# Second attention of a two-layer Flamingo block: query and key rows in two fp32r parts, two heads in the two row halves of TensorE

## The chip, the cores and the metric

One core of a Trainium2 chip runs the whole program in one launch. The metric is the device time of one execution in microseconds (us), the median over runs. Engines are called TensorE (PE in the profile, PEld for its weight loads), VectorE (DVE), ScalarE (ACT), GpSimd (POOL) and SyncE (SP, which issues most DMAs here).

## The reference, cut to what matters

Four batches of 256 tokens, width 256, pass two layers. Layer 0 is a quantised cross product with the context and a mixture of eight experts. Layer 1, in which the change lies, is an attention of the tokens to the 256 context rows and a routed low-rank map:

```python
def _L1_xattn_ref(hidden_states, memory_tokens, memory_mask, norm_w, wq, wk, wv, wo, wg):
    ...
    H, NH = 256, 16
    HD = H // NH
    scale = HD ** (-0.5)
    x = rmsnorm(hidden_states, norm_w)
    q = (x @ wq.T).reshape(B, L, NH, HD)
    k = (memory_tokens @ wk.T).reshape(B, M, NH, HD)
    v = (memory_tokens @ wv.T).reshape(B, M, NH, HD)
    attn = jnp.einsum('blhd,bmhd->bhlm', q, k) * scale
    attn = jnp.where(memory_mask[:, None, None, :], attn, -jnp.inf)
    attn = jax.nn.softmax(attn, axis=-1)
    attn = jnp.nan_to_num(attn, nan=0.0)
    out = jnp.einsum('bhlm,bmhd->blhd', attn, v).reshape(B, L, C)
    out = out @ wo.T
    gate = jax.nn.sigmoid(x @ wg.T)
    return gate * out
...
x = x + jnp.tanh(g_xattn[1]) * _L1_xattn_ref(_layernorm(x), ctx_2048, mask, ...)
```

A head has 16 channels, so a score is a product over 16 rows. Float32 precision is kept by splitting q and k into parts of fewer bits and summing the products of the parts.

## The kernel before, in words

The program has no planner: every engine runs a list of instructions written out by hand, and semaphores (names s_...) order them across engines. SyncE's list is one DMA queue, which is served in order.

*Up to the attention.* The first layer's experts fill about 83 to 247 us. Beside them GpSimd splits the keys into three bf16 parts (`key_parts(c)`, four operations for each half of the channels, after the rows of experts 1 and 2 are added). After the last expert's weights SyncE stores the parts in DRAM (`KP_d`), loads them back as packed rows (`Kp`: for each head 6 x 16 rows, the parts in the order of `K_PART`, a mask row and three rows of ones), then loads the layer's weights and the values (`v_rows`). GpSimd's `prepare()` waits for these values before it adds the last expert (`add(7)`), and after that SyncE reloads the residual rows X. From X come the norm, the transposes and, in three chunks of tiles (`CHUNKS`), the products for q; ScalarE writes the first bf16 part of each, VectorE the other two (L1347 to L1354). SyncE stores the parts and loads them back as packed rows `Qp`, first for batch 0 (two tiles), then for the other six tiles.

*The attention.* Both packed tensors have the rows on partitions: 96 rows of products and one for the mask (97, `ROWS_S`), with three more for the negated maximum of a query's scores (100, `ROWS_ST`). For each batch b the scores are made twice. `scores(b, n)` (TensorE, L1756), in 16 units of one tile of 128 queries and two heads, gives rows of queries from which VectorE takes the maximum (`max_unit`, L1365); units alternate between PSUM banks 0 and 1. The maxima are negated, split in three bf16 parts (`max_parts`, five operations), transposed by TensorE and copied (`max_copy`), and SyncE writes them into `Qp` (`max_rows(b)`). `scores_T(b, hp)` (L1777), for a pair of heads, gives the scores with keys on partitions, maxima already taken off, and ScalarE's Exp (L959) turns 128 x 1024 of them into `probs` (two buffers). `pv(b, hp)` (L1789) multiplies a pair's probabilities with the values, in float32, each head in its own 32 columns of the array (`psum[6][r:r + 32]`), and after every second pair ScalarE copies a chunk of four heads (`copy_chunk`, L979).

A pass of the loop `attention(b, u)` has eight steps, one a pair of heads. TensorE's list in a step is: `scores_T` of this pair, `pv` of the pair before, and units of scores for batch b + 1 (table `UNITS`: 4, 2, 2, 3, 5 and then none in steps 0 to 4). In between lies what remains of batch b - 1: in step 0 `gather_sums` (L1812, the softmax sums), in steps 2 and 3 `inverse_rows` (L1822, the inverted sums spread over rows), in step 4 the two halves of `out_product` (L1830), all float32 on 128 rows. VectorE inverts the sums in step 0 (`invert_sums`), normalises in steps 2 and 3 (`apply_inverses`, L1398) and applies the gate in step 5. Batch 0's scores run ahead of the loop, alternating with the gate's products. Batches 1 and 2 are the one turn of a loop instruction. In pass 3 there is no batch ahead; instead the weights of the last stage are transposed and split, one piece a step (`map_weights`).

*Waits around it.* TensorE starts pass 0 when the second load of packed queries is complete (`s_qpk[1]`). `scores_T` waits for the Exp two pairs back, `pv` for the Exp of its pair, and a unit of scores for the maximum two units back.

## Time and profile before

Three runs took 497.8 us (median), 496.37 and 499.35. The profiled execution took 495.91 us; its span, from the first to the last instruction, is 494.1 us, and the 1.8 us between them lie around the span.

| engine | busy us | share of span | instructions |
|---|---|---|---|
| TensorE, matmuls | 388.4 | 79% | 2524 |
| TensorE, weight loads | 312.8 | 63% | 2524 |
| VectorE | 302.3 | 61% | 610 |
| ScalarE | 232.5 | 47% | 408 |
| GpSimd | 150.3 | 30% | 144 |

The busy time of matmuls is modelled for their ends, so shares of TensorE are read with care; its pitch, from one matmul to the next in the chain of waits, is safer. The chain that ended last is 53% TensorE, 20% VectorE, 9% DMA and 6% "issue", which is time in which an engine waited for nothing that the profile shows. Of the DMA issues the page lists key_parts<-W as one of 1536 KB, W<-key_parts as six of 512 KB, query_parts<-W as three of 128 and three of 384 KB, and W<-query_parts as six of 128 and six of 384 KB. (W is the name under which most tensors of this program stand, since they lie in one large buffer.)

### The profile page before, as it was taken

To read this page: it belongs to the slowest core of one execution; us is meant where nothing else is said; L and a number is where in the kernel's file an instruction comes from. 1 tells how busy PE (TensorE), PEld (TensorE's weight loads), DVE (VectorE), ACT (ScalarE), POOL (GpSimd) and SP (SyncE) were. 2 spreads that over 40 slices of the span, in tenths; PEclk is the share of its full clock that TensorE was granted. 3 is DMA by queue.
4 is the path that set the end of the run, shared out by engine and by line. 5 is a ranking of instruction groups with operands and counts; after the bars stand their busy time and mean duration, and the time that the engine had idled before them with its cause. 6 is when DMAs were issued, how large, how long until landed. Compare 5 with 4: busy or idle time off the path is not lost.

```text
span 494.1 us, 6912 instructions
## 1 busy us (share of the span) xinstructions
PE 388.4 (79%) x2524; PEld 312.8 (63%) x2524; DVE 302.3 (61%) x610; ACT 232.5 (47%) x408; POOL 150.3 (30%) x144
## 2 busy tenths in 40 slices
PE   0836864799998999999905491888999898899995
PEld 0515753798987989889803271435545465698984
DVE  4997792565768867656307671557475543678872
ACT  2746310675765667655422312344333664284741
POOL 2035117025186861340640000000101002266664
PEclk9887566899999999999965887799999999999999
DMA  8960603108457374899932799900000000000000
GB/s 268 385 229 4 200 0 104 55 25 259 160 126 233 62 225 168 252 113 136 178 52 79 138 146 122 170 4 1 3 1 1 2 0 1 0 13 23 11 23 21
DMA packets 52013, 49.36 MB, mean 100 GB/s; under 512 B 19447, under 2 KB 44857, under 8 KB 51979
## 3 DMA queue, kind: packets, MB, share of 16 engines
q1 hardware_dynamic: 48267, 44.19, 37.0%
q0 software_dynamic: 3712, 4.72, 5.4%
q8 instruction: 20, 0.33, 0.3%
q14 instruction: 14, 0.11, 0.1%
HBM read 38.71 MB, written 10.10 MB: 99 GB/s over the span
## 4 chain that ended last, share of the span: by engine, by line
PE 53%; DVE 20%; DMA 9%; issue 6%; ACT 6%; POOL 4%; SPq 1%; POOLq 0%; ACTq 0%; DVEq 0%
PE PS L1802 6%; DMA residual_rows<-W,SM 4%; PE PS L1644 4%; PE PS L1646 4%; PE PS L1645 4%; DVE SM L1365 3%; PE PS L1766 3%; PE PS L1830 3%; PE PS L1785 2%; PE PS L1663 2%; PE PS L1665 2%; PE PS L1664 2%; DMA W<-in_ctx_dram 2%; PE PS L1931 2%; PE PS L1812 2%
## 5 line engine op out<-in xcount | busy, mean ns | idle before, releaser
L1644 PE MATMUL PS<-xT_high,w_high 128*128 128x288 f32 x224 | 67.6, 302 | 4.1 <-DVE SCR L1255 2.6
L1646 PE MATMUL PS<-xT_high,w_low 128*128 128x288 f32 x224 | 67.4, 301 | 0.0
L1645 PE MATMUL PS<-xT_low,w_high 128*128 128x288 f32 x224 | 67.3, 300 | 0.0
L1365 DVE TENSOR_REDUCE SM<-PS 128x2 f32<-128x512 f32 x64 | 40.7, 682 | 40.1 <-PE PS L1766 39.9
L640 POOL DMA_INDIRECT residual_rows<-W,SM x24 | 39.3, 1636 | 73.8 <-ACT W L860 55.1
L1156 DVE TENSOR_TENSOR w_low<-W,w_high 128x896 fp32r<-128x896 f32 x48 | 57.9, 1215 | 0.0
L959 ACT ACTIVATE W<-PS 128x1024 f32<-128x1024 f32 x32 | 32.6, 1027 | 51.0 <-PE PS L1785 50.5
L1255 DVE TENSOR_TENSOR SCR<-SCR,PS 128x288 f32<-128x288 f32 x56 | 25.3, 451 | 50.7 <-PE PS L1646 43.3
L1644 PEld LDWEIGHTS PS<-xT_high,w_high 128*128 128x128 f32 x224 | 43.4, 194 | 4.5 <-DVE SCR L1255 2.8
L787 ACT ACTIVATE w_high<-W 128x896 fp32r<-128x896 f32 x48 | 45.0, 947 | 0.0
L1645 PEld LDWEIGHTS PS<-xT_low,w_high 128*128 128x128 f32 x224 | 43.5, 194 | 0.0
L1646 PEld LDWEIGHTS PS<-xT_high,w_low 128*128 128x128 f32 x224 | 43.4, 194 | 0.0
L840 ACT ACTIVATE SCR<-PS 128x288 f32<-128x288 f32 x56 | 23.0, 411 | 38.5 <-PE PS L1646 38.0
L1766 PE MATMUL PS<-W 97*128 97x256 bf16 x128 | 22.7, 292 | 19.1 <-issue 9.2
L1802 PE MATMUL PS<-W 128*32 128x256 f32 x256 | 34.9, 392 | 2.2 <-ACT W L959 2.0
L1663 PE MATMUL PS<-hT_high,w_high 128*128 128x288 f32 x112 | 34.4, 307 | 0.3 <-DVE hT_low L1259 0.3
L1259 DVE TENSOR_TENSOR hT_low<-SCR,hT_high 128x288 fp32r<-128x288 f32 x56 | 29.0, 519 | 8.2 <-ACT hT_high L846 8.2
L846 ACT ACTIVATE hT_high<-SCR 128x288 fp32r<-128x288 f32 x56 | 24.8, 443 | 18.4 <-DVE SCR L1255 15.6
L1664 PE MATMUL PS<-hT_low,w_high 128*128 128x288 f32 x112 | 33.0, 295 | 0.0
L1665 PE MATMUL PS<-hT_high,w_low 128*128 128x288 f32 x112 | 33.0, 295 | 0.0
L1766 PEld LDWEIGHTS PS<-W 97*128 97x128 bf16 x128 | 10.3, 101 | 33.5 <-issue 20.4
L631 POOL DMA_INDIRECT SCR<-xn_rows,SM x24 | 23.6, 983 | 25.9 <-PE PS L1627 13.9
(275 smaller groups left out, 867.0 us busy)
## 6 DMA issues: line engine op xcount, KB each, us to landing
W<-in_L_ffn_w_dram SPq DMA_DIRECT2D x24, 896.0 KB, 8.3
W<-key_parts SPq DMA_DIRECT2D x6, 512.0 KB
W<-query_parts SPq DMA_DIRECT2D x6, 384.0 KB, 13.1
key_parts<-W SPq DMA_DIRECT2D x1, 1536.0 KB, 14.9
query_parts<-W SPq DMA_DIRECT2D x3, 384.0 KB, 3.7
X<-in_x_dram SPq DMA_DIRECT2D x2, 512.0 KB, 4.0
W<-in_ctx_dram SPq DMA_DIRECT2D x1, 1024.0 KB, 8.8
residual_rows<-X SPq DMA_DIRECT2D x1, 1024.0 KB, 4.5
```

Source lines behind the costliest of these rows:

```text
L640: nc.gpsimd.indirect_dma_start(ACC_d[:, :], bass.IndirectOffsetOnAxis(ap=sc_i[0:n, col:col + 1], axis=0), ys[e % 2][0:n, c, :], None, comp ...
L787: nc.scalar.activation(w_hi[e % 2][:, part], wt(e)[:, part], ACT.Copy).then_inc(s_whi, 1)
L1156: nc.vector.tensor_tensor(w_lo[e % RAW][:, part], wt(e)[:, part], w_hi[e % 2][:, part].bitcast(F32), ALU.subtract).then_inc(s_wlo, 1)
L1365: nc.vector.tensor_reduce(mx[:, lt, 2 * hp:2 * hp + 2], psum[n % 2].rearrange("p (g m) -> p g m", g=2), AX_X, ALU.max).then_inc(s_mx, 1)
L1644: nc.tensor.matmul(dst, hi[:, block], xT_hi[e % 2][:, k, :], start=(k == 0), stop=False)
L1645: nc.tensor.matmul(dst, hi[:, block], xT_lo[e % 2][:, k, :], start=False, stop=False)
L1646: last = nc.tensor.matmul(dst, lo[:, block], xT_hi[e % 2][:, k, :], start=False, stop=(k == KD - 1))
L1663: nc.tensor.matmul(dst, hi[:, block], hT_hi[:, u, :], start=(j == 0), stop=False)
L1664: nc.tensor.matmul(dst, hi[:, block], hT_lo[:, u, :], start=False, stop=False)
L1665: last = nc.tensor.matmul(dst, lo[:, block], hT_hi[:, u, :], start=False, stop=(j == JF - 1))
L1766: last = nc.tensor.matmul(psum[n % 2][:, i * S:(i + 1) * S], Qp[0:ROWS_S, h, bass.ds(b * S + lt * P, P)], Kp[0:ROWS_S, h, bass.ds(b * S, S ...
L1802: last = nc.tensor.matmul(psum[6][r:r + 32, 0:S], v_wide[:, m, h, :], probs[hp % 2][:, i, m, :], start=(m == 0), stop=(m == TB - 1))
```

## The change

Queries and keys are split into two fp32r parts instead of three bf16 parts. With three products of parts (high with high, high with low, low with high) a head has 48 rows, with the mask row 49 and with two rows for the maximum 51. Two heads of a pair lie one below the other, the even one from partition 0 and the odd one from partition 64, and their matmuls take the two row halves of TensorE, writing to two PSUM banks. `scores` makes a whole pair (two heads, two tiles) in one group, `pv` a quarter of the heads (four heads, four column groups) in one group after every second step; `probs` has four buffers. Scores run four pairs ahead: four pairs of batch 1 before pass 0, and then one pair in each step, at its end (`pair_ahead`). The parts are stored, loaded and packed as float32; the maxima are copied as two fp32r parts out of a float32 transpose. Loops over batches are written out on TensorE, VectorE and ScalarE.

```diff
-UNITS = [([0, 1], [2, 3]), ([4, 5], []), ([6, 7], []), ([8, 9, 10], []), ([11, 12], [13, 14, 15]), ([], []), ([], []), ([], [])]
-LAST_UNITS = 4
+AHEAD = 4
...
+NP = NH // 2
+Q_PART = (0, 0, 1)
+K_PART = (0, 1, 0)
+ROWS_QK = 3 * HD
+ROWS_S, ROWS_ST = ROWS_QK + 1, ROWS_QK + 3
+ROW_HALF = P // 2
...
+def pair_ahead(b, hp):
+    return (b + 1, AHEAD + hp) if hp < NP - AHEAD else (b + 2, hp - AHEAD)
...
-            sp.dma_start(KP_d.rearrange("j (c p) t -> p (j c) t", p=P),
-                         k_parts.rearrange("p j (c t) -> p (j c) t", c=KD)).then_inc(s_kpst, 16)
-            sp.wait_ge(s_kpst, 16)
+            for j in range(2):
+                sp.dma_start(KP_d[j].rearrange("(c p) t -> p c t", p=P), k_halves[j]).then_inc(s_kpst, 16)
+            sp.wait_ge(s_kpst, 32)
...
             for n, j in enumerate(K_PART):
-                sp.dma_start(Kp[n * HD:(n + 1) * HD, :, :], KP_d[j].rearrange("(h d) t -> d h t", d=HD)).then_inc(s_kp, 16)
-            sp.dma_start(Kp[ROWS_QK:ROWS_S, :, :], ROW_d[0:1, :].unsqueeze(1).to_broadcast([1, NH, B * S])).then_inc(s_kp, 16)
-            sp.dma_start(Kp[ROWS_S:ROWS_ST, :, :], ROW_d[1:2, :].unsqueeze(1).to_broadcast([3, NH, B * S])).then_inc(s_kp, 16)
+                for i in range(2):
+                    sp.dma_start(rows_of(Kp, i, n * HD, (n + 1) * HD), KP_d[j].rearrange("(h i d) t -> i d h t", i=2, d=HD)[i]).then_inc(s_kp, 16)
+            for i in range(2):
+                sp.dma_start(rows_of(Kp, i, ROWS_QK, ROWS_S), ROW_d[0:1, :].unsqueeze(1).to_broadcast([1, NP, B * S])).then_inc(s_kp, 16)
+                sp.dma_start(rows_of(Kp, i, ROWS_S, ROWS_ST), ROW_d[1:2, :].unsqueeze(1).to_broadcast([2, NP, B * S])).then_inc(s_kp, 16)
...
             for h, (tiles, made) in enumerate(((FIRST, 2), (OTHERS, 6))):
...
+                for j in range(2):
+                    sp.dma_start(QP_d[j].rearrange("(c p) t -> p c t", p=P)[:, :, part], q_halves[j][:, :, part]).then_inc(s_qst[h], 16)
+                sp.wait_ge(s_qst[h], 32)
                 for n, j in enumerate(Q_PART):
-                    sp.dma_start(Qp[n * HD:(n + 1) * HD, :, part], QP_d[j].rearrange("(h d) t -> d h t", d=HD)[:, :, part]).then_inc(s_qpk[h], 16)
+                    for i in range(2):
+                        sp.dma_start(rows_of(Qp, i, n * HD, (n + 1) * HD)[:, :, part],
+                                     QP_d[j].rearrange("(h i d) t -> i d h t", i=2, d=HD)[i][:, :, part]).then_inc(s_qpk[h], 16)
             def max_rows(b):
                 sp.wait_ge(s_nmc, b + 1)
-                for j in range(3):
-                    sp.dma_start(Qp[ROWS_S + j:ROWS_S + j + 1, :, bass.ds(b * S, S)], mT[j * NH:(j + 1) * NH, :]).then_inc(s_nmd, 16)
+                for j in range(2):
+                    for i in range(2):
+                        sp.dma_start(rows_of(Qp, i, ROWS_S + j, ROWS_S + j + 1)[:, :, bass.ds(b * S, S)], mT[i * NP:(i + 1) * NP, j, :].bitcast(F32)).then_inc(s_nmd, 16)
...
             pool.wait_ge(s_kvTc, 2)
+            pool.wait_ge(s_kvT, 2)
+            pool.wait_ge(s_scc, 2)
...
+                link(nc.gpsimd.tensor_copy(k_high[:, half], k32[:, half]))
+                nc.gpsimd.tensor_tensor(k_low[:, half], k32[:, half], k_high[:, half].bitcast(F32), ALU.subtract).then_inc(s_kpart, 1)
...
-                    if not isinstance(g, int) or g >= 2:
-                        act.wait_ge(s_PV, g - 1)
+                    if hp % 2 == 0 and (not isinstance(b, int) or g >= 4):
+                        act.wait_ge(s_PV, b * 4 + hp // 2 - 1)
...
-                    nc.scalar.activation(probs[hp % 2].rearrange("p g m l -> p (g m l)"), PS[:, v * BANK:(v + 2) * BANK], ACT.Exp).then_inc(s_pt, 1)
+                    nc.scalar.activation(probs[hp % 4].rearrange("p g m l -> p (g m l)"), PS[:, v * BANK:(v + 2) * BANK], ACT.Exp).then_inc(s_pt, 1)
                     if hp % 2 == 0 and hp:
...
-                    link(nc.vector.scalar_tensor_tensor(rest, psum[Q_BANK[i] + c][:, 0:n], ATT_SCALE, q_parts[:, 0, part], ALU.mult, ALU.subtract))
-                    link(nc.vector.tensor_copy(q_parts[:, 1, part], rest))
-                    nc.vector.tensor_tensor(q_parts[:, 2, part], rest, q_parts[:, 1, part], ALU.subtract).then_inc(s_qp, 1)
+                    nc.vector.scalar_tensor_tensor(q_parts[:, 1, part], psum[Q_BANK[i] + c][:, 0:n], ATT_SCALE, q_parts[:, 0, part].bitcast(F32),
+                                                   ALU.mult, ALU.subtract).then_inc(s_qp, 1)
...
+            def max_pair(b, hp):
+                for i in range(2):
+                    v.wait_ge(s_S, b * 16 + 2 * hp + i + 1)
+                    nc.vector.tensor_reduce(mx[:, :, i * NP + hp], psum[i].rearrange("p (t m) -> p t m", t=TB), AX_X, ALU.max).then_inc(s_mx, 1)
             def max_parts(b):
...
+                nc.vector.tensor_scalar(mneg, mx, -1.0, NO_KEY, ALU.mult, ALU.min).then_inc(s_nm, 1)
             def max_copy(b):
                 v.wait_ge(s_nmp, b + 1)
-                if not isinstance(b, int) or b:
-                    v.wait_ge(s_nmd, 48 * b)
-                nc.vector.tensor_copy(mT[0:3 * NH, :], psbf[0][0:3 * NH, 0:S]).then_inc(s_nmc, 1)
+                if b:
+                    v.wait_ge(s_nmd, 64 * b)
+                nc.vector.tensor_copy(mT[0:NH, 0, :], psum[0][0:NH, 0:S]).then_inc(chain, 1)
+                v.wait_ge(chain, b + 1)
+                nc.vector.tensor_tensor(mT[0:NH, 1, :], psum[0][0:NH, 0:S], mT[0:NH, 0, :].bitcast(F32), ALU.subtract).then_inc(s_nmc, 1)
...
-            def attention(b, u, ahead=True):
...
+            def attention(b, u):
+                ahead = b + 1 < B
                 for hp in range(8):
-                    if before and hp in (2, 3):
+                    if b and hp in (2, 3):
                         apply_inverses(b - 1, hp - 2, 1 - u)
...
-                    if before and hp == 0:
+                    if ahead and hp == AHEAD:
+                        max_copy(b + 1)
+                    if pair_ahead(b, hp)[0] < B:
+                        max_pair(*pair_ahead(b, hp))
+                    if b and hp == 0:
                         invert_sums(b - 1)
...
-                    if ahead and hp == LAST_UNITS:
+                    if ahead and hp == AHEAD - 1:
                         max_parts(b + 1)
-                    if ahead and hp == LAST_UNITS + 1:
-                        max_copy(b + 1)
...
-                    if before and hp == 5:
+                    if b and hp == 5:
...
-            for n in range(16):
-                max_unit(0, n)
+            for hp in range(NP):
+                max_pair(0, hp)
             max_parts(0)
             max_copy(0)
+            for hp in range(AHEAD):
+                max_pair(1, hp)
...
+            for b in range(B):
+                attention(b, b % 2)
...
+            def scores(b, hp):
+                g = b * 16 + 2 * hp
+                for lt in range(TB):
+                    for i in range(2):
+                        if lt == 0:
+                            if g >= 2:
+                                pe.wait_ge(s_mx, g - 1 + i)
+                            if hp == 0 and i == 0 and b:
+                                pe.wait_ge(s_nmc, b)
+                        rows = slice(i * ROW_HALF, i * ROW_HALF + ROWS_S)
+                        last = nc.tensor.matmul(psum[i][:, lt * S:(lt + 1) * S], Qp[rows, hp, b * S + lt * P:b * S + (lt + 1) * P],
+                                                Kp[rows, hp, b * S:(b + 1) * S], start=True, stop=True)
+                        if lt == TB - 1:
+                            last.then_inc(s_S, 1)
             def max_transposes(b):
                 pe.wait_ge(s_nm, b + 1)
-                pe.sem_inc(s_alone, 1)
                 for lt in range(TB):
-                    last = nc.tensor.transpose(psbf[0][0:3 * NH, lt * P:(lt + 1) * P], mparts[:, lt, :, :].rearrange("p j h -> p (j h)"), ident_bf[:, :])
+                    last = nc.tensor.transpose(psum[0][0:NH, lt * P:(lt + 1) * P], mneg[:, lt, :], ident[:, :])
...
             def scores_T(b, hp):
                 g = b * 8 + hp
-                if not isinstance(g, int) or g >= 2:
+                if g >= 2:
                     pe.wait_ge(s_pt, g - 1)
...
+                for m in range(TB):
+                    for i in range(2):
+                        rows = slice(i * ROW_HALF, i * ROW_HALF + ROWS_ST)
+                        last = nc.tensor.matmul(psum[2 + 2 * (hp % 2) + i][:, m * S:(m + 1) * S], Kp[rows, hp, b * S + m * P:b * S + (m + 1) * P],
+                                                Qp[rows, hp, b * S:(b + 1) * S], start=True, stop=True)
...
+            def pv(b, c):
+                pe.wait_ge(s_pt, b * 8 + 2 * c + 2)
...
-                if hp % 2 == 0 and (not isinstance(b, int) or b * 4 + c >= 1):
+                if not isinstance(b, int) or b * 4 + c >= 1:
                     pe.wait_ge(s_A, b * 4 + c)
...
+                for m in range(TB):
+                    for i in range(HC):
+                        r = 32 * i
+                        last = nc.tensor.matmul(psum[6][r:r + 32, 0:S], v_wide[:, m, c * HC + i, :],
+                                                probs[(2 * c + i // 2) % 4][:, i % 2, m, :], start=(m == 0), stop=(m == TB - 1))
...
-            def attention(b, u, ahead=True):
...
+            def attention(b, u):
+                ahead = b + 1 < B
                 for hp in range(8):
...
                     if hp == 0:
...
+                        if b:
                             gather_sums(b - 1, 1 - u)
...
-                        pe.wait_ge(s_nmd, 48 * (b + 1))
+                        pe.wait_ge(s_nmd, 64 * (b + 1))
                     scores_T(b, hp)
-                    if before and hp in (2, 3):
+                    if b and hp in (2, 3):
                         inverse_rows(b - 1, hp - 2)
...
+                    if hp and hp % 2 == 0:
+                        pv(b, hp // 2 - 1)
+                    if b and hp == 4:
+                        out_product(b - 1, 1 - u, 0)
+                    if ahead and hp == AHEAD:
                         max_transposes(b + 1)
+                    if b and hp == 4:
+                        out_product(b - 1, 1 - u, 1)
+                    if pair_ahead(b, hp)[0] < B:
+                        scores(*pair_ahead(b, hp))
...
+                pv(b, 3)
+            pe.wait_ge(s_kp, 16 * (2 * len(K_PART) + 6))
+            pe.wait_ge(s_qpk[0], 16 * 2 * len(Q_PART))
+            for hp in range(NP):
+                scores(0, hp)
+                if hp == 0:
+                    pe.wait_ge(s_qp, 4)
+                gate(hp)
             max_transposes(0)
...
-            pe.wait_ge(s_qpk[1], 16 * 6)
+            pe.wait_ge(s_qpk[1], 16 * 2 * len(Q_PART))
             pe.wait_ge(s_spread, 1)
...
+            for hp in range(AHEAD):
+                scores(1, hp)
+            for b in range(B):
+                attention(b, b % 2)
...
```

## Rows read from the trace of the kernel before

**Rows 1.** Busy table by stage: length, busy PE PEld DVE ACT POOL, clock, DMA.

```profile
299.00:309.30 10.30, 1.10 (x11) 0.89 (x10) 0.28 (x1) 2.37 (x3) 0.00 (x0) 0.65 1.12 132
...
332.40:358.70 26.30, 23.88 (x163) 13.73 (x162) 15.46 (x28) 9.60 (x12) 1.90 (x3) 1.00 0.01 2
358.70:385.00 26.30, 23.39 (x160) 13.43 (x159) 15.34 (x27) 9.60 (x12) 1.89 (x3) 1.00 0.01 2
```

**Rows 2.** Chain of waits in pass 1: start us, us, what.

```profile
341.41 0.86 PE PS L1822 x4
...
343.63 0.70 DVE SM L1365
...
344.38 0.39 PE PS L1766 x2
344.77 0.44 PE PS L1785 x4
345.21 0.99 PE PS L1802 x8
346.20 1.92 PE PS L1830 x8
...
348.56 1.73 PE PS L1830 x8
```

**Rows 3.** Timeline of SyncE's queue: start us, us, engine, line, operation, count.

```profile
129.83 0.89 SPq L444 DMA_DIRECT2D W<-in_L_ffn_w_dram  x2
...
149.43 0.89 SPq L444 DMA_DIRECT2D W<-in_L_ffn_w_dram  x2
...
170.48 0.90 SPq L444 DMA_DIRECT2D W<-in_L_ffn_w_dram  x2
...
281.38 1.55 SPq L511 DMA_DIRECT2D query_parts<-W  x3
...
286.50 2.80 SPq L515 DMA_DIRECT2D W<-query_parts  x6
```

**Rows 4.** Busy table by stage, two stretches of transfers; last columns DMA share, GB/s.

```profile
288.00:306.00 18.00, 10.62 (x62) 7.48 (x60) 9.56 (x20) 4.76 (x7) 0.00 (x0) 0.88 1.12 121
281.40:286.20 4.80, 2.05 (x7) 1.67 (x8) 1.98 (x5) 0.00 (x0) 0.00 (x0) 0.52 1.00 271
```

**Rows 5.** Timeline, GpSimd and VectorE, in expert 2.

```profile
144.32 1.08 DVE L1156 TENSOR_TENSOR w_low<-W,w_high 128x896 fp32r<-128x896 f32 x1
...
146.38 2.24 POOL L621 TENSOR_TENSOR W<-W 128x1024 f32<-128x1024 f32 x1
...
146.90 2.67 DVE L1156 TENSOR_TENSOR w_low<-W,w_high 128x896 fp32r<-128x896 f32 x1
```

**Rows 6.** Timeline of GpSimd; in brackets the idle time before and its releaser.

```profile
249.33 0.61 POOL L645 COPY W<-W 128x512 f32<-128x512 f32 x1 [2.66 <-DMA W<-values]
```

**Rows 7.** Instructions of two lines: count, ns min/median/max, first and last start, forms.

```profile
L1353 DVE CAST W<-W x6: 293/294/426, 271.0 to 280.2; 128x256 bf16<-128x256 f32 x4, 128x512 bf16<-128x512 f32 x2
...
L1354 DVE TENSOR_TENSOR W<-W x6: 424/426/693, 271.3 to 280.7; 128x256 bf16<-128x256 f32 x4, 128x512 bf16<-128x512 f32 x2
```

**Rows 8.** Chain of waits, last stage, fp32r products.

```profile
419.24 0.32 PE PS L1961
419.56 0.12 PE PS L1962
```

**Rows 9.** Groups by line and shape, 332.4 to 358.7: busy, mean ns; idle before.

```profile
L1365 DVE TENSOR_REDUCE SM<-PS 128x2 f32<-128x512 f32 x17 | 10.8, 680 | 13.1 <-PE PS L1766 13.1
...
L1812 PE MATMUL PS<-SCR,sum_cols 128*16 128x256 f32 x8 | 1.9, 380 | 0.0
...
L1392 DVE RECIPROCAL W<-W 16x256 f32<-16x256 f32 x1 | 1.7, 1742 | 0.0
...
L1398 DVE TENSOR_TENSOR SCR<-SCR,PS 128x512 f32<-128x512 f32 x2 | 1.4, 686 | 0.6 <-PE PS L1822 0.6
...
L1390 DVE TENSOR_SCALAR W<-PS 16x256 f32<-16x256 f32 x1 | 0.4, 412 | 0.8 <-PE PS L1812 0.8
```

## What the change is expected to do to the time

> **What bounds the kernel now.** I read the busy table by stage first, then the chain of waits, then the groups of one pass, then the transfers. The change lies in the second attention, the four passes (one per batch) from 309.3 to 417 us; the reader is to see in the stage table [rows 1] that TensorE is busy 23.9 and 23.4 of 26.3 us in passes 1 and 2, VectorE 15.4, ScalarE 9.6, and that ahead of the passes TensorE idles almost all of 299.0 to 309.3. In the chain [rows 2] nearly every piece of a pass is TensorE: 0.11 us a matmul for the bf16 scores (four in 0.44), 0.99 for the values of one head pair, 1.73 to 1.92 for half an output product; VectorE comes in only where a reduction holds back the scores (0.70). So inside a pass TensorE's order is the limit. Ahead of it the limit is a transfer: the second load of packed queries, issued from 286.50 [rows 3], is 6 x 384 KB = 2.36 MB; at the 121 GB/s of [rows 4] that is 19.5 us, which ends the idle stretch at 309.3.
>
> **Term 1, the expert stage: 0 us (-3 to +4).** The key split on GpSimd loses two of four operations in each of two experts. Two rows [rows 5] show what they cost VectorE: GpSimd's 2.24 us difference runs while VectorE's difference for the weights takes 2.67 instead of 1.08. The experts that hold them last 21.05 us from load to load (149.43 to 170.48) against 19.60 for the one before (129.83 to 149.43) [rows 3]: 1.45 lost, twice. The copy and difference that stay are the first two; the last two push VectorE past its slack. I take 1.7 back of the 2.9 (bounds 0 and 2.9). Against it: the store of keys grows from 1.5 to 2.0 MB; at the 271 GB/s of the only stretch with such a store [rows 4] that is 1.9 us, behind an expert's load; I take 1.5. The packed keys are 3 MB as before, and the mask and one rows grow from 128 to 192 KB: 0.5 us at 121 GB/s (0 to 2, as all of it goes to few partitions). SyncE issues ten transfers of keys and rows for eight, 0.47 each (six in 2.80, [rows 3]), and GpSimd meets two more waits ahead of the mask row, on the transposed and the scaled context, work of the first stage that is long over; both stand beside slower things. All the transfers are one queue, and its last member, the values, is what GpSimd waits for at 249.33 (2.66 us) [rows 6] before it adds the last expert and the rows can be reloaded. Sum -1.7 + 1.5 + 0.5 = +0.3, called 0.
>
> **Term 2, the query path: -1.1.** Of the three VectorE operations per chunk only the first stays. In the last chunk that leaves out a conversion of 0.43 and a difference of 0.69 with their links [rows 7], so the second store starts at about 280.1 instead of 281.38 [rows 3]. There are two stores instead of three but 1.57 MB instead of 1.18; against the 5.1 us from store to load now I take 5.3, since the first load's end moves out of their way. The load then starts 1.1 earlier. It has the same six transfers of 384 KB to 16 partitions each, in runs of 3 KB instead of 1.5 KB; the same rate, so its end moves by -1.1 (bounds -3 and +1). Batch 0's scores and maxima, which stand beside it, end before TensorE's idle stretch begins at 299.0 [rows 1]; still hidden.
>
> **Prices inside a pass.** An fp32r matmul of 256 columns has a pitch of 0.12 us, and 0.32 as the first one after a matmul on another number of rows: 0.20 for a change of shape [rows 8]. No row shows two row halves at work. Side by side a group of four (two heads, two tiles) takes 2 x 0.12 = 0.24; one after the other 0.48, against 0.44 in bf16 now. I take 0.24, as the values, whose pairs sit in two column groups, take 0.99 for what costs 1.73 on all columns [rows 2], so groups do overlap; the other end is a rival. A quarter of values (four heads in four column groups) I take at the 0.99 of a pair: bounds 0.99 and 1.98. Every score group beside a 128-row product now pays 0.20 that it didn't pay. Reductions 0.68 each, two per pair; inverses 0.41 + 1.74; normalising 0.69 a half; gather 1.90; spreading 0.86 [rows 9]. The maxima's chain becomes one operation, the transposes and two copies; I keep it near its present two microseconds, 1.5 of it uncovered.
>
> The Trainium skill, page "TensorE: Matmul & The Clock Gate", section "Part 3: Packing small matmuls", has four row tiles at 3.07 times one, not four; by that share a group would take 0.31, and the sum would be about 3 us smaller. No run here shows it; my column row above has 1.75 of 2.
>
> **Term 3, passes 1 and 2: -2.3 and -4.3.** The new order has one handshake per step: one group of scores into two banks, two reductions, and the next group can't complete until the second of them is done. Such a step lasts 1.36 + 0.5 = 1.86 (0.05 and 0.39 from a reduction over TensorE to the next in [rows 2]). Pass 1 from the first reduction of step 0: reductions to 1.4, inverses to 3.6 (they stand behind the pair in VectorE's queue), spreading to 4.6, first half normalised at 5.65, values 0 meanwhile to 5.6, scores 2 to 6.1, reductions to 7.6, second half to 8.35, reductions to 9.7. TensorE in step 4: scores 8.3, values 1 to 9.4, half the output to 11.35, transposes 11.6, second half 13.35, scores 13.8. Then three handshake steps: reductions end at 15.3, 17.2, 19.3 (the gate's product falls in the last), scores 7 at 19.75, values 3 to 20.8, ScalarE's copy 21.4, gather 23.25, scores 24.0. So 24.0 instead of 26.3: TensorE gives up 4.0 on values and 3.2 on scores, and gets 4.9 back in changes of shape and in waits for VectorE, which is what is late next. Pass 2 has no scores ahead in steps 4 to 7, so the three handshakes go: after 13.35 the Exps and values 2 and 3 end at 18.8 and the gather starts at 19.45, 2.0 earlier: 22.0 instead of 26.3.
>
> **Term 4, pass 0 and pass 3: +1.0 and -0.5.** Four score groups of batch 1 now stand alone ahead of pass 0: the first takes 0.45, eleven handshakes of 1.86 follow to the end of the pass, the maxima's chain adds 1.5 and the last values and their copy 1.2: 23.6 from the start to the first gather, where it now takes 23.1; +0.5 more because the clock is low there (the granted clock of 299.0 to 309.3 is 0.65, mostly the lower of its two levels, 1.2 GHz, after TensorE stood idle [rows 1]) and the lone groups give it little to do. Pass 3 never had scores ahead; its first half is held by ScalarE (its Exps and the weight copies for the last stage), which the change leaves alone; in steps 5 to 7 a step of 2.02 loses about 0.2.
>
> The loops written out cost nothing: they ran once. The fourth transfer of maxima per batch lands more than a step before it is wanted (max copied at 12.8 of 24). Everything after 417 is untouched.
>
> **Sum.** 0 - 1.1 + 1.0 - 2.3 - 4.3 - 0.5 = -7.2: span 494.1 to 486.9, execution 495.91 to 488.7. The profiled execution is 1.9 under the median of the runs; on the median 497.8 the forecast is 490.6.
>
> **Rivals.**
> The row halves don't overlap: a group takes 0.48, 0.24 more. On the path are about 12 groups in pass 0, 14 in pass 1, 9 in pass 2, 5 in pass 3: 40 x 0.24 = 9.6, so +2.4: 500.2. It decides from 0.42 a group, the price of bf16 now. For it: no row has a row half at work. Against: the column groups overlap. 14%.
>
> The handshakes eat it: if VectorE's turn costs 0.8 instead of 0.5, 12 + 6 + 2 steps add 6: 496.6, no change. For it: one pair of banks where two units alternated; and VectorE's idle time in a pass is now ended almost wholly by such scores [rows 9]. 15%.
>
> The two halves load side by side: then the 19.5 us of packed queries halve, pass 0 starts when the first maxima are done (about 299.5, near the start of the idle stretch of [rows 1]: -9.7 instead of -1.1), and the keys' queue shortens by some 3: 479. Against it: now too one transfer goes to rows 0 to 15 and the next to 16 to 31, and they keep to 121 GB/s. 9%. The rule behind it is in the Trainium skill, "SBUF — State Buffer", section "Door 1: The DMA port swizzle": partitions 64 and up have ports of their own.
>
> The forecast itself: 62%, its own range 485 to 495.
>
> **How the numbers follow.** What a measurement of this kernel can tell from no change is about 0.5%, 2.5 us. Faster: the forecast but for its edge, the loads, and a part of the second rival: 0.72. Same: 0.14. Slower: 0.14. The range 481 to 499 leaves out the double-rate loads and the worse half of the first rival.
>
> **What will show it.** Right: score groups with a pitch near 0.06 us a matmul; four groups of 0.99 for the values of a pass where there were eight; gathers 24 and 22 us apart; VectorE's reductions ended mostly by TensorE scores in steps 5 to 7; packed queries still at about 120 GB/s and pass 0 near 308. Wrong: a group at 0.4 or more, a pass over 26, a stage of experts that ends more than 4 us off 257.7.

## The result: slower by 2%, and the profile after

The changed kernel took 507.24 us (median of four, 505.26 to 509.42) against 497.09 before (493.58 to 499.35): ratio 1.0205, 95% interval 1.017 to 1.024. The forecast was 490.6 with a range up to 499. Span 505.1 instead of 494.1, 11.0 us more. The mean granted clock of TensorE over the span is 0.854 where it was 0.909.

The busy table by stage, kernel after; first TensorE's wait for the packed queries, then passes 0 to 3, each pass but the first from gather to gather (columns as in [rows 1]):

```profile
302.55:310.47 7.92, 0.00 (x0) 0.03 (x1) 0.00 (x0) 1.28 (x1) 0.00 (x0) 0.72 1.05 142
310.47:340.88 30.41, 25.40 (x146) 14.18 (x146) 16.48 (x27) 9.73 (x12) 0.26 (x1) 0.50 0.51 62
...
340.88:367.69 26.81, 22.68 (x162) 13.31 (x163) 15.08 (x24) 9.62 (x12) 1.89 (x3) 0.82 0.01 2
367.69:394.04 26.35, 21.73 (x146) 12.10 (x146) 10.11 (x16) 9.51 (x12) 1.89 (x3) 0.76 0.01 2
394.04:424.08 30.04, 25.74 (x168) 15.46 (x169) 14.24 (x25) 19.35 (x28) 2.42 (x4) 0.82 0.00 1
```

The same stretches of the kernel before (its passes 1 and 2 are in [rows 1]):

```profile
309.29:332.42 23.13, 20.29 (x135) 9.62 (x135) 11.47 (x23) 9.59 (x12) 0.27 (x1) 0.86 0.70 86
...
385.00:413.08 28.08, 24.69 (x168) 15.34 (x168) 14.23 (x25) 19.49 (x28) 2.40 (x4) 1.00 0.00 1
```

The column before the DMA share is the granted clock, a mean of the two levels: 0.50 is 1.2 GHz throughout, 1.00 is 2.4 GHz. Before, passes 1 to 3 ran at 1.00 throughout. After, pass 0 runs wholly at 1.2 GHz and the others at 0.76 to 0.82. So pass 0 is 7.28 us longer, passes 1 to 3 are +0.53, +0.05 and +1.96. The start of pass 0 is 1.18 later (310.47 for 309.29), and what follows the passes takes 81.0 in both. 1.18 + 7.28 + 0.53 + 0.05 + 1.96 = 11.0.

The chain of waits, kernel after: a turn of pass 0, a quarter of values there, the first gather, and a quarter and two score groups in pass 1 at the high clock (columns as in [rows 2]):

```profile
315.21 0.70 DVE SM L1384
315.92 0.04 issue
315.96 0.58 PE PS L1776
316.54 0.02 issue
316.56 0.60 PE PS L1776 x2
317.15 0.02 issue
317.18 0.70 DVE SM L1384
...
321.78 1.86 PE PS L1809 x16
...
340.88 3.25 PE PS L1819 x8
...
355.13 0.24 PE PS L1795 x2
355.37 1.01 PE PS L1809 x16
```

The unit prices of the forecast hold at the high clock: a score group 0.24 (the profile merges four matmuls into "x2" where two are side by side), a quarter 1.01, as the 0.24 and 0.99 taken. At the low clock the quarter costs 1.86, and the turn between TensorE and VectorE 1.97 (315.21 to 317.18), of which TensorE has 1.18. In the rows of pass 1, `L1776` is the score line, and VectorE's reductions are unchanged but for their idle time:

```profile
L1384 DVE TENSOR_REDUCE SM<-PS 128x2 f32<-128x512 f32 x16 | 10.2, 680 | 9.4 <-PE PS L1776 9.4
L1776 PE MATMUL PS<-k_packed,q_packed 49*128 49x256 f32 x32 | 5.4, 354 | 2.3 <-DVE SM L1384 2.3
```

680 ns each, as in [rows 9]; their idle time before them is 9.4 where it was 13.1.

### The profile page after: what moved, and what is told of

Read it like the earlier page. It is cut to its first block, busy times and chain, and to the rows that moved or that the text cites. A ratio compares the mean times of both kernels' runs of the same rounds, so it can differ in the third digit from the quotient of the medians.

```text
span 505.1 us, 6865 instructions
## 1 busy us (share of the span) xinstructions
PE 396.6 (79%) x2524; PEld 318.2 (63%) x2524; DVE 292.1 (58%) x586; ACT 232.4 (46%) x408; POOL 144.2 (29%) x140
## 4 chain that ended last, share of the span: by engine, by line
PE 56%; DVE 19%; issue 7%; DMA 6%; ACT 6%; POOL 4%; SPq 1%; POOLq 0%; ACTq 0%; DVEq 0%
PE PS L1776 5%; PE PS L1655 4%; PE PS L1653 4%; PE PS L1654 4%; PE PS L1809 4%; PE PS L1837 3%; DVE SM L1384 3%; PE PS L1672 3%; PE PS L1819 2%; PE PS L1674 2%; PE PS L1673 2%; PE PS L1829 2%; PE PS L1760 2%; PE PS L1929 2%; PE PS L1636 2%
## 5 line engine op out<-in xcount | busy, mean ns | idle before, releaser
L1176 DVE TENSOR_TENSOR w_low<-W,w_high 128x896 fp32r<-128x896 f32 x48 | 55.3, 1160 | 0.0
L1776 PE MATMUL PS<-k_packed,q_packed 49*128 49x256 f32 x128 | 28.3, 426 | 20.3 <-issue 9.1
L863 ACT ACTIVATE SCR<-PS 128x288 f32<-128x288 f32 x56 | 23.1, 412 | 41.7 <-PE PS L1655 41.1
L1776 PEld LDWEIGHTS PS<-k_packed,q_packed 49*128 49x128 f32 x128 | 16.9, 243 | 36.2 <-issue 19.6
L1279 DVE TENSOR_TENSOR hT_low<-SCR,hT_high 128x288 fp32r<-128x288 f32 x56 | 27.0, 482 | 8.2 <-ACT hT_high L869 8.2
L668 POOL COPY W<-W 128x512 f32 (+1 forms) x4 | 2.4, 612 | 91.8 <-PE PS L1809 89.7
```

Of the source, the lines that this page charges most:

```text
L1176: nc.vector.tensor_tensor(w_lo[e % RAW][:, part], wt(e)[:, part], w_hi[e % 2][:, part].bitcast(F32), ALU.subtract).then_inc(s_wlo, 1)
L1776: last = nc.tensor.matmul(psum[i][:, lt * S:(lt + 1) * S], Qp[rows, hp, b * S + lt * P:b * S + (lt + 1) * P], Kp[rows, hp, b * S:(b + 1) * ...
```

## The experiments

The theories: **A**, the passes lose because TensorE's clock falls; **B**, they lose to the turns between TensorE and VectorE, whatever the clock.

**Work for nothing in the gaps (e5).** TensorE gets 128x128 float32 products of the identity wherever it waited.

```diff
+            def keep_busy(n, bank=6):
+                for _ in range(n):
+                    nc.tensor.matmul(psum[bank][:, S:S + P], ident[:, :], ident[:, :], start=True, stop=True)
...
+                    if b == 0 and (hp % 2 or hp == AHEAD):
+                        keep_busy(3 if hp == AHEAD else 2, 7)
+                    if b and hp in (5, 7):
+                        pe.wait_ge(s_A, b * 4 + (hp - 1) // 2)
+                        keep_busy(2)
                     if pair_ahead(b, hp)[0] < B:
                         scores(*pair_ahead(b, hp))
+                    if b and hp == 1:
+                        keep_busy(5)
...
+            keep_busy(32)
             pe.wait_ge(s_qpk[1], 16 * 2 * len(Q_PART))
...
                 scores(1, hp)
+                keep_busy(5 if hp < AHEAD - 1 else 0, 7)
```

> The changed kernel with extra 128x128 float32 products of the identity, whose results nobody reads, in TensorE's gaps: 32 ahead of pass 0, 5 behind each of three lone score groups, 2 or 3 in the waiting steps of pass 0, 5 behind step 1 and 2 in steps 5 and 7 of the other passes. Theory A (the gaps lower the clock, and the low clock is the loss): the clock stays near 1.0 from 290 to 390, pass 0 (first score group to first gather) 24.5 instead of 30.4, the next two 25 and 24 instead of 26.8 and 26.4, 495 us. Theory B (the turns between TensorE and VectorE set the passes at either clock): 504 to 512.

Measured: 491.08 us (490.12 to 492.66), ratio to before 0.987 [0.984, 0.991]. Its passes in the busy table:

```profile
308.63:335.20 26.57, 25.09 (x198) 17.32 (x198) 16.48 (x27) 9.73 (x12) 0.26 (x1) 0.81 0.61 76
335.20:358.32 23.12, 21.51 (x180) 14.15 (x180) 15.08 (x24) 9.62 (x12) 1.89 (x3) 1.00 0.01 2
358.32:379.74 21.42, 19.70 (x164) 12.66 (x164) 10.10 (x16) 9.62 (x12) 1.90 (x3) 1.00 0.01 2
379.74:406.92 27.18, 22.97 (x187) 15.55 (x187) 14.28 (x25) 19.61 (x28) 2.42 (x4) 1.00 0.00 1
```

More work (pass 1 has 180 matmuls recorded for 162), and 16 us less. B falls. Passes 1 and 2 take 23.1 and 21.4, close to the 24.0 and 22.0 of the forecast, as soon as the clock is 1.00.

**Only ahead of pass 0 (e2).** Of the edit above, the 32 products in the wait for queries alone.

```diff
+            keep_busy(32)
             pe.wait_ge(s_qpk[1], 16 * 2 * len(Q_PART))
```

> Only the 32 products ahead of pass 0, in the stretch in which TensorE waits for the packed queries. Theory A (the gaps inside the passes lower the clock): pass 0 starts at 2.4 GHz, falls again within the lone score groups, and gains 1 to 2.5 us: 505. Rival A2 (the idle stretch ahead of pass 0 alone puts the clock down and the pass only fails to raise it): the clock stays high through pass 0, which takes about 24 instead of 30.4: 500.

Measured: median 505.1 of ten, but from 496.4 to 506.8, three of them under 499; those three have a mean clock of 0.88 to 0.89 over the span, the other seven 0.86 to 0.87. The profiled one, at 506.37, has a clock of 1.00 up to the first lone score groups and 0.50 from there:

```profile
307.50:311.00 3.50, 3.50 (x34) 3.50 (x33) 0.00 (x0) 0.00 (x0) 0.00 (x0) 1.00 1.03 300
311.00:314.30 3.30, 1.78 (x13) 1.05 (x11) 1.88 (x3) 0.00 (x0) 0.00 (x0) 1.00 1.52 175
314.30:318.00 3.70, 2.93 (x12) 1.99 (x12) 2.34 (x5) 0.00 (x0) 0.00 (x0) 0.50 1.02 73
```

So the idle stretch ahead of pass 0 isn't the cause by itself: after a stretch in which TensorE was busy 1.78 of 3.30 us the clock is low again. A2 fails for most executions and may hold for a few.

**The same time filled with thinner products (e9).** As e5, but the filling is fp32r, 49 rows in one row half, 256 columns, two for each product of the identity.

```diff
-                for _ in range(n):
-                    nc.tensor.matmul(psum[bank][:, S:S + P], ident[:, :], ident[:, :], start=True, stop=True)
+                for _ in range(2 * n):
+                    nc.tensor.matmul(psum[bank][:, S:2 * S], Kp[0:ROWS_S, 0, 0:P], Kp[0:ROWS_S, 0, 0:S], start=True, stop=True)
```

> As e5 (the changed kernel with extra products in TensorE's gaps), but the extra products are of the attention's own kind: fp32r, 49 rows in one row half, 256 columns, two of them (0.24 us) for each 128x128 float32 product of the identity (0.22 us); nobody reads them. Theory A (gaps): time filled is time filled, the clock stays up as in e5, 491 (488 to 494). Rival A3 (it is the half-filled array, not the gaps, that brought the clock down): the clock stays at 1.2 GHz through most of pass 0 and in stretches of the others, 502 to 510.

Measured: 502.12 (495.09 to 505.05, ten runs). In the busy table, two stretches of its wait for queries, in which TensorE does nothing but these products:

```profile
302.50:305.90 3.40, 3.40 (x28) 3.40 (x29) 0.00 (x0) 1.13 (x1) 0.00 (x0) 0.99 1.03 119
305.90:309.30 3.40, 3.40 (x18) 3.40 (x17) 0.00 (x0) 0.00 (x0) 0.00 (x0) 0.50 1.04 152
```

And from its chain of waits, these products as one piece:

```profile
302.48 10.90 PE PS L1767 x62
```

TensorE is busy without a gap, and the clock falls from 1 to 0.50 all the same; with the identity's products in the same place (e2) it stayed at 1.00. So being busy was not enough: A3 holds there, and "gaps" alone, as theory A had it, is too narrow. The type by itself isn't it either: the experts multiply fp32r parts on 128 rows in the same kernels, and the granted clock of the changed kernel from 90 to 240 us is 0.99. The time of e9 says less than its clock, since these products last until 313.37, and pass 0 starts only then (310.47 in the changed kernel). In passes 1 to 3 of e9, where gathers, spreading and output products of 128 rows stand among the thin ones, the clock was 1.00, 0.92 and 1.00 and the passes 23.0, 22.6 and 27.2. Pass 0 has no such products. The change's own scores are the same kind (49 and 51 rows, though in both halves); how its loss divides between thin products and gaps, and which of rows, row half and columns tells, was not separated, since no two free PSUM banks were left for filling both halves.

**Head-major score groups (e3).** Both tiles of the even head, then both of the odd one.

```diff
-                for lt in range(TB):
-                    for i in range(2):
+                for i in range(2):
+                    for lt in range(TB):
```

> Only the order of a score group is changed: both tiles of the even head, then both of the odd one, so that the even head's products run while VectorE reduces the odd head of the group before. Where a step now is reduction, reduction, TensorE (1.97 us at the low clock, 1.75 at the high one), VectorE's two reductions should follow each other without a gap: 1.4 to 1.5 a step. Theory B (turns): 17 such steps at 0.4 to 0.5 less, 7 to 8 us: 499.5. Theory A (clock): the steps get shorter too, but the clock stays at 1.2 GHz where it does now, the values and output products at that clock are then what is late, and 3 to 5 us are gained: 503.

Measured: 503.99 (498.62 to 505.63), 3.2 under the changed kernel; pass 0 28.86 at 0.50. The turns of pass 0 do get shorter; what that is worth at the high clock, e7 and e12 tell.

**Values by pairs (e10).** The 16 matmuls of a quarter in another order, one pair of column groups and then the other.

```diff
-                for m in range(TB):
-                    for i in range(HC):
+                for m, i in [(m, i) for h in range(2) for m in range(TB) for i in (2 * h, 2 * h + 1)]:
```

> One part of the change half undone: the values of a quarter go as two pairs of column groups again, the second pair behind the first, so that a quarter should take about 1.5 us at 2.4 GHz instead of 1.0, in 16 places: 8 us more work for TensorE and no gap filled on purpose. By the sum at a fixed clock it costs up to 8: 512 to 515. Theory A (gaps lower the clock): the longer values fill part of the gaps, the time at the low clock falls from 68 us to 30 to 55, and most of the cost comes back: 503 to 509.

Measured: 502.15 (497.38 to 505.56, ten runs). The test did not do what it was made for. A quarter in its chain of waits, at either clock:

```profile
320.98 1.88 PE PS L1808 x16
...
347.93 1.01 PE PS L1808 x16
```

A quarter costs what it cost (1.86 and 1.01). The starts in the trace fit this: in either order the sixteen start four at a time, 0.21 to 0.24 us apart (355.31, 355.55, 355.77, 355.98 in the changed kernel; 347.86, 348.10, 348.32, 348.54 in e10). In the kernel before, whose list has both tiles of one head behind each other, they start two at a time, at the same distance. So e10 changed which heads are neighbours, not how many instructions run side by side, and its expectation of 1.5 was wrong. It is the changed kernel with TensorE's work in another order, and its 497 to 506 tell how far one instruction mix spreads when the clock falls at other moments. Differences of 3 to 5 us among kernels with a falling clock (e3 too) say little about what an edit itself costs.

**Two queues for the packed queries (e4; e8 in the kernel before).** ScalarE issues three of the six second loads.

```diff
-                    for i in range(2):
+                    for i in range(2 - h):
...
+            part = slice(OTHERS[0] * P, (OTHERS[-1] + 1) * P)
+            act.wait_ge(s_qst[1], 32)
+            for n, j in enumerate(Q_PART):
+                act.dma_start(rows_of(Qp, 1, n * HD, (n + 1) * HD)[:, :, part],
+                              QP_d[j].rearrange("(h i d) t -> i d h t", i=2, d=HD)[1][:, :, part]).then_inc(s_qpk[1], 16)
```

> Of the six second loads of packed queries the three for the odd heads (partitions from 64 up) are issued by ScalarE on its own queue, beside SyncE's three for the even heads (partitions 0 to 47). If the two halves of the partitions have their own way in, 23.4 us from the first issue to TensorE's restart become 13 to 15, and pass 0 then waits for the first maxima: restart near 304 instead of 310.5, 501 us. If the 16 DMA engines are what is full (their busy share is 1.04 in this stretch), nothing changes: restart at 310.5, 507.

In the kernel before, e8:

```diff
-                for n, j in enumerate(Q_PART):
+                for n, j in list(enumerate(Q_PART))[0:6 - 3 * h]:
...
+            for n, j in list(enumerate(Q_PART))[3:6]:
+                act.dma_start(Qp[n * HD:(n + 1) * HD, :, part], QP_d[j].rearrange("(h d) t -> d h t", d=HD)[:, :, part]).then_inc(s_qpk[1], 16)
```

> The kernel before the change, with three of its six second loads of packed queries (partitions 48 to 95) issued by ScalarE on its own queue. If two queues serve the packed rows side by side whatever the layout, TensorE restarts near 303 instead of 309.3 and the kernel takes 491 to 492. If only the partitions from 64 up have their own way in, one of the three pairs still meets in one half (16 to 31 beside 64 to 79 and 32 to 47 beside 80 to 95 part, 0 to 15 beside 48 to 63 don't): restart near 305, 493 to 494.

Measured: e4 499.4 (493.81 to 502.45), pass 0 from 304.86; e8 491.64, ratio 0.9875 [0.984, 0.991], pass 0 from 304.59. The stretch 288 to 300 of the changed kernel, of e4 and of e8, in this order (last column GB/s):

```profile
288.00:300.00 12.00, 11.72 (x52) 7.31 (x50) 8.52 (x15) 2.03 (x4) 0.00 (x0) 0.96 1.04 125
```
```profile
288.00:300.00 12.00, 11.99 (x43) 7.34 (x41) 6.57 (x11) 3.08 (x4) 0.00 (x0) 0.66 1.02 173
```
```profile
288.00:300.00 12.00, 10.22 (x59) 7.03 (x57) 8.94 (x18) 3.94 (x6) 0.00 (x0) 0.97 1.02 166
```

The busy share of the DMA engines is 1.0 in all three, yet two queues carry 1.3 to 1.4 times as much. It was no proof of a full path. e8 came out at the time expected of two queues "whatever the layout" (491 to 492), but its start lies nearer to the 305 of the other case than to 303; two of the three transfers on its second queue go to partitions from 64 up. Its first pair decides more: partitions 0 to 15 beside 48 to 63, both below 64, in the stretch

```profile
288.50:291.50 3.00, 2.92 (x19) 2.05 (x18) 2.58 (x4) 1.91 (x3) 0.00 (x0) 0.98 0.92 198
```

In the same stretch e4, with 0 to 15 beside 64 to 79, moves 195 GB/s. So the second queue tells, and a place in the other half isn't needed for it. (The Trainium skill, "SBUF — State Buffer", section "Door 1: The DMA port swizzle", on which the third rival leant, gives partitions 64 and up ports of their own; that these made the gain, the two runs don't show.) In the middle of the loads both fall to 115 to 117 GB/s (293 to 296 in e8, 292 to 295 in e4); why is open.

**Combinations (e6, e7, e11, e12).** e6 is e4 and e3; e7 adds the products of e5 but those ahead of pass 0; e12 is e4 and e5's products, nine ahead of pass 0, without e3; e11 is e8 with 18 such products ahead of pass 0 in the kernel before. What is new in e12 and in e11:

```diff
+            keep_busy(9)
             pe.wait_ge(s_qpk[1], 16 * 2 * len(Q_PART))
```
```diff
+            keep_busy(18)
             pe.wait_ge(s_qpk[1], 16 * 6)
```

> The two queues for the packed queries and the head-major score groups together. If the two gains just add (the queue moves the start of pass 0 by -5.6 us, the order shortens the steps), the time is 496 (507.2 - 7.8 - 3.5 by the medians of the runs with one of them). By theory A the shorter idle stretch and the shorter steps also leave fewer gaps: less time at the low clock than in either alone, 491 to 494. By theory B no more than the sum.

> Both edits and the extra products in the gaps of the passes (none ahead of pass 0). Theory A: clock 1.0 through the passes, pass 0 about 24, the next ones 24 and 22.5, 486 to 490 us, faster than the kernel before the change. Theory B: the extra products only lengthen TensorE's list: 494 to 500.

> The kernel before the change, with two queues for its packed queries as in e8 (491.6) and 18 extra products ahead of pass 0. It is the fair partner of e7 (486.5). Theory A: its passes had no gaps, so only its first low stretch (10 us at 1.2 GHz, of which some 7 in pass 0) can go: 489 to 490. If the change is worth at a full clock what the forecast had (7 us), e7 or e12 lies 3 to 6 under this one.

> e7 without the head-major order (score groups again by tile, both row halves side by side), with 9 extra products ahead of pass 0. With the clock up, the order's worth is the turn: 1.75 a step against 1.4 to 1.5, 11 steps of pass 0 and 3 of pass 1 on the path: 14 x 0.3 = 4 us. Theory B for the turns: 490 to 491; if the order's worth in e3 came only through the clock, 486 to 487 as in e7.

| run | us (range) | ratio to before, 95% |
|---|---|---|
| e6 | 498.29 (495.52 to 501.49) | 1.002 [0.999, 1.005] |
| e7 | 486.51 (484.11 to 489.90) | 0.978 [0.973, 0.984] |
| e11 | 491.74 (491.27 to 492.20) | 0.988 [0.984, 0.992] |
| e12 | 483.78 (481.78 to 485.44) | 0.973 [0.968, 0.978] |

e6 is a miss for theory A, which had 491 to 494: the shorter steps lifted the clock in passes 1 and 3 only (0.50, 0.91, 0.76 and 0.92), and not even the plain sum of e3 and e4 (496) was reached. e11 missed its 489 to 490, though its pass 0 is at the full clock and 1.8 shorter than in the kernel before (21.33 for 23.13; its gathers are at 326.64, 352.94, 379.18 and 407.26):

```profile
305.31:326.64 21.33, 17.66 (x136) 8.78 (x134) 11.42 (x23) 9.58 (x12) 0.31 (x1) 1.00 0.71 85
```

e12 beats both kernels. Its passes, and a turn in pass 0 from its chain of waits:

```profile
302.58:326.08 23.50, 21.24 (x200) 15.07 (x199) 16.49 (x27) 9.73 (x12) 0.26 (x1) 1.00 0.73 103
326.08:349.20 23.12, 21.50 (x181) 14.16 (x181) 15.07 (x24) 9.62 (x12) 1.89 (x3) 1.00 0.01 3
349.20:370.63 21.43, 19.71 (x165) 12.68 (x165) 10.10 (x16) 9.62 (x12) 1.90 (x3) 1.00 0.01 2
370.63:397.80 27.17, 22.98 (x187) 15.55 (x187) 14.28 (x25) 19.62 (x28) 2.42 (x4) 1.00 0.00 1
```
```profile
308.52 1.30 DVE SM L1390 x2
309.82 0.04 issue
309.87 0.51 PE PS L1786 x2
310.38 1.28 DVE SM L1390 x2
```

At 2.4 GHz the turn is 1.86 (308.52 to 310.38), the forecast's very number. e12 is 8.0 under e11, its partner without the change, where the forecast had 7.2: about that is what the change is worth at a full clock. The profiled pair (spans 480.0 and 489.4) has 9.4, in these parts: pass 0 starts 2.7 earlier and is 2.2 longer, passes 1 to 3 are 3.2, 4.8 and 0.9 shorter, and the rest is the same. The signs are the forecast's, the sizes are not, and e12 ran at two levels (481.8 and 482.3, 485.2 and 485.4): that 8.0 lies so close to 7.2 is partly luck. e7's passes 1 and 2 take 23.0 and 21.4 (gathers at 330.57, 353.60 and 375.02), those of e12 23.1 and 21.4: at the high clock the order of e3 is worth nothing there. Of the 4 us expected of it, these passes were to give 0.9 (three steps of 0.3), pass 0 the rest; e7's pass 0, 25.4, is no fair pair, since e12 alone has products ahead of it.

**The rows of the keys behind the values (e13, one execution).** The four transfers of mask and one rows are issued after the values.

```diff
-            for i in range(2):
-                sp.dma_start(rows_of(Kp, i, ROWS_QK, ROWS_S), ...
-                sp.dma_start(rows_of(Kp, i, ROWS_S, ROWS_ST), ...
...
             sp.dma_start(v_rows.rearrange("p (t d) -> p t d", d=D), ...
+            for i in range(2):
+                sp.dma_start(rows_of(Kp, i, ROWS_QK, ROWS_S), ...
+                sp.dma_start(rows_of(Kp, i, ROWS_S, ROWS_ST), ...
```

> The four transfers of mask and one rows of the keys go behind the layer's weights and the values in SyncE's queue. From the issue of the packed keys to GpSimd's first copy after the values the kernel before took 41.35 us and the changed one 43.43. If the rows (192 KB to few partitions) are the 2.1 us more, GpSimd's copy comes 41 to 42 us after the issue; if the 3 MB of packed keys themselves load slower in their new layout, it stays at 43 to 44. The whole time moves by 2 us at most, less than one look can tell.

Measured: issue at 206.18, GpSimd's copy at 246.50, with no wait for the values any more, 40.3 after the issue. So the copy came 3.1 earlier than the changed kernel's 43.43. The values themselves landed 32.3 after their issue at 210.55, so 36.7 after the issue of the keys, against 43.4 in the changed kernel: the four transfers held up the queue by 6.7, and GpSimd could use 3.1 of it. No cost of the keys' new layout shows; what the two row transfers of the kernel before cost, no run tells. The time, 505.52, is no verdict.

In its timeline, the copy that waited 2.66 us in [rows 6] follows its predecessor:

```profile
245.94 0.61 POOL L684 COPY W<-W 128x512 f32<-128x512 f32 x1
246.50 0.60 POOL L668 COPY W<-W 128x512 f32<-128x512 f32 x1
```

## Why the prediction was wrong

The step that failed is the clock. It was asked for one place only ("+0.5 more because the clock is low there", term 4), and passes 1 and 2 were summed at 2.4 GHz without a word, though the same terms said that TensorE's work would shrink and that it would wait for VectorE. Priced by the runs: the four passes took 113.6 us after and 95.2 in e12 at a full clock, 18.4 us; in e5, still low for 10 us, 98.3. Point by point:

- **Term 1** (0, -3 to +4): +1.47 at the reload of X. Timeline of SyncE after, answering [rows 3], with the issue of the last expert's weights, the packed keys, X and the second packed queries:

```profile
189.72 0.88 SPq L461 DMA_DIRECT2D W<-in_L_ffn_w_dram  x2
...
207.14 2.81 SPq L495 DMA_DIRECT2D k_packed<-key_parts  x6
...
259.21 1.41 SPq L523 DMA_DIRECT2D X<-residual_rows  x3
...
287.07 2.72 SPq L535 DMA_DIRECT2D q_packed<-query_parts  x6
```

  The last expert's weights were asked for 1.9 earlier (189.72 for 191.57), as forecast (1.7). The keys' store took 1.0 of that (1.5 forecast). 2.1 more, where 0.5 was forecast, lie between the keys' issue and GpSimd's copy; they fit the rows (e13), which were priced at 121 GB/s, but go to one and two partitions each. The last 0.2 come between that copy and the reload.
- **Term 2** (-1.1): -0.29. The issue of the load came 0.90 nearer to the reload of X (1.1 forecast); the load itself took 0.6 longer.
- **Prices:** right at the high clock; for the quarter of values no row stood behind the choice of 0.99 over 1.98, so that it came out is luck. Two row halves give 2.0 of 2: four matmuls in 0.24, where the thin ones of e9 in one half take 0.12 each (28 in 3.40). The Trainium skill, "TensorE: Matmul & The Clock Gate", section "Part 3: Packing small matmuls", has 3.07 for four row tiles; by its share, carried over to two halves as an estimate, a group would have been priced too high here.
- **Terms 3 and 4:** -2.3, -4.3, +1.0 and -0.5 were forecast. At a full clock on both sides (e12 against e11) they are -3.2 (23.12 for 26.30), -4.8, +2.2 and -0.9; e12's pass 0 holds added products, so the 2.2 is not the change's alone. In the changed kernel +0.5, +0.05, +7.3 and +2.0.
- **Rivals:** row halves overlap, so the first is out; the second's turn of 0.8 is 0.56 at a full clock (1.86 less 1.30), out too. The third needs the second queue, which the change doesn't have. The case that came was in none of them. The slower side stood at 14% for another reason.

The kernel before showed a low clock at 302 to 316 (granted 0.51), and I read it as the price of an idle stretch only. The Trainium skill, "TensorE: Matmul & The Clock Gate", section "Part 1: The HAM clock gate", says that the low clock is the default and that activity lifts it; e9 shows that being busy is not always enough (0.50 at 3.40 of 3.40 us).

## What to carry to other kernels

A change that gives TensorE less to do, or thinner products, is to be priced at both clocks: ask of each stage what granted clock it will have, from a stage of the trace in which TensorE does as little, and don't carry the old stage's clock over. Where a good change comes out slower and the granted clock has fallen, put full-height products into the waits before the change is given up: here that turned +10 us into -6. Two queues for loads to few partitions are worth a try even where the DMA engines show as full.

## What was not expected of the hardware

- TensorE busy 3.40 of 3.40 us with fp32r products of 49 rows was granted 0.50 (e9); busy 3.50 of 3.50 with 128-row float32 products it was granted 1.00 (e2).
- A DMA share of 1.0 carried 125 GB/s from one queue and 173 from two (e4).
- Sixteen values products in four column groups take 1.01 us in either order, and start four at a time (e10).
- One kernel with a falling clock spread over 8 us (e10, 497.4 to 505.6), the kernel before over some 5.
